# Mixing 512 own tokens in one pass, with other homes for some products and loads

**Profiler page.** How to read it: one execution, slowest core, us unless ns; L and a number is a source line. 1 busy time by engine, 2 the same in 40 slices (tenths; PEclk the granted TensorE clock), 3 DMA queues, 4 the chain that set the end, 5 groups by cost and what they waited for, 6 DMA issues and landing times. The chain is left out here.

```text
span 202.1 us, 2284 instructions; the slowest of 8 cores (189.2 to 202.1 us)
## 1 busy us (share of the span) xinstructions
PE 155.0 (77%) x646; PEld 104.6 (52%) x646; DVE 133.7 (66%) x283; ACT 132.3 (65%) x248; POOL 91.9 (45%) x54
## 2 busy tenths in 40 slices
PE   4899996952285344776889549879896989899993
PEld 4434642640163222652354235344586979698992
DVE  0040036679999999967999959999854814556430
ACT  2151677699999988873257405374558779797951
POOL 1009992059997894985866443544412000000000
PEclk9979995576559655559999975799999999999999
DMA  4997000000000000000000000000000000000001
GB/s 57 304 308 258 3 0 0 5 0 0 0 2 0 0 6 0 2 3 0 0 0 0 0 0 0 2 3 2 0 0 0 3 0 0 0 3 0 0 3 58
DMA packets 1976, 5.17 MB, mean 26 GB/s; under 512 B 227, under 2 KB 867, under 8 KB 1956
## 3 DMA queue, kind: packets, MB, share of 16 engines
q1 hardware_dynamic: 1956, 4.92, 8.2%
HBM read 4.66 MB, written 0.26 MB: 24 GB/s over the span
## 5 line engine op out<-in xcount | busy, mean ns | idle before, releaser
L555 POOL TENSOR_TENSOR U<-U,cs 128x1024 f32<-128x1024 f32 x16 | 37.7, 2360 | 25.6 <-DVE U L970 16.6
L547 POOL TENSOR_TENSOR EP<-EP,one_role 128x1024 f32<-128x1024 f32 x14 | 32.7, 2371 | 14.6 <-ACT EP L706 14.6
L1258 PE MATMUL PS<-U,M 128*128 128x512 f32 x64 | 32.7, 641 | 0.2 <-issue 0.2
L1258 PE MATMUL PS<-front_rounded,pick 96*128 96x256 f32 x64 | 21.4, 431 | 10.6 <-ACT cs L730 8.4
L625 ACT ACT_TABLE_LOAD x19 | 24.4, 1283 | 7.8 <-issue 4.9
L720 ACT ACTIVATE A<-front,a_neg 128x256 f32<-128x256 f32 x64 | 26.9, 498 | 3.2 <-DVE U L970 3.2
L730 ACT ACTIVATE cs<-PS 128x512 f32<-128x512 f32 x16 | 9.5, 592 | 24.5 <-PE PS L1258 22.4
L1258 PEld LDWEIGHTS PS<-front_rounded,pick 96*128 96x128 f32 x64 | 14.0, 249 | 21.6 <-issue 20.7
L1258 PE MATMUL PS<-fa,WH 128*128 128x256 f32 x160 | 22.9, 291 | 1.6 <-DVE fa_t L1044 1.1
L1258 PE MATMUL PS<-front,M 128*128 128x256 f32 (+2 forms) x32 | 14.7, 577 | 10.5 <-ACT front L670 5.0
L970 DVE TENSOR_TENSOR_SCAN U<-A,state,PS 128x256 f32<-128x256 f32 x32 | 21.3, 726 | 2.1 <-issue 1.9
(11 more groups left out here) (115 smaller groups left out, 219.7 us busy)
## 6 DMA issues: line engine op xcount, KB each, us to landing
U<-fmats SPq DMA_DIRECT2D x4, 640.0 KB, 10.5
M<-mats SPq DMA_DIRECT2D x1, 704.0 KB, 12.6
M<-mats SPq DMA_DIRECT2D x1, 360.0 KB, 6.8
x_extra<-extra SPq DMA_DIRECT2D x1, 256.0 KB, 4.6
x_own<-own SPq DMA_DIRECT2D x1, 256.0 KB, 4.6
outT<-EP SPq DMA_DIRECT2D x2, 128.0 KB, 1.8
w_in<-w_x SPq DMA_DIRECT2D x1, 128.0 KB, 4.4
t_rep<-rep SPq DMA_DIRECT2D x1, 128.0 KB, 12.0
```

Source lines behind the costliest of these rows:

```text
L547: ended(pool.tensor_tensor(EP[:, n % NE, :, :], EP[:, n % NE, :, :], FP.dx[:, :, :], ALU.mult), "P")
L555: ended(pool.tensor_tensor(u, u, c, ALU.mult), h)
L1258: return te.matmul(out, w, x, start=start, stop=stop, **kw)
```

**Old kernel.**

| what | value |
|---|---|
| median time | 204.84 us |
| span of the profiled execution, slowest core (core 3) | 202.1 us |
| spans of cores 0, 2, 4, 6 (first role) | 189.2, 189.2, 194.2, 193.5 us |
| spans of cores 1, 3, 5, 7 (second role) | 199.4, 202.1, 201.0, 200.3 us |
| busy on core 3 | TensorE 155.0, VectorE 133.7, ScalarE 132.3, GpSimd 91.9 us |
| VectorE busy, 50 to 80 us | 10.00, 9.94, 9.94 of each 10 us |
| TensorE busy, 160 to 190 us | 9.16, 9.07, 9.54 of each 10 us |

**Computes.**

```python
def mixing(x, W_in, conv_w, conv_b, W_xproj, W_dt, b_dt, A_log, D_param, W_out):
    x_b, z = jnp.split(x @ W_in, 2, axis=-1)
    xpad = jnp.pad(x_b, ((0, 0), (3, 0), (0, 0)))
    xc = conv_b
    for k in range(4):
        xc = xc + xpad[:, k:k + Tlen, :] * conv_w[:, k]
    xc = _silu(xc)
    proj = xc @ W_xproj
    delta_raw, B_in, C_in = proj[..., :8], proj[..., 8:24], proj[..., 24:]
    delta = jax.nn.softplus(delta_raw @ W_dt + b_dt)
    A_bar = jnp.exp(delta[..., None] * -jnp.exp(A_log))
    Bx = delta[..., None] * B_in[:, :, None, :] * xc[..., None]
    def step(h, ins):
        a_t, bx_t, c_t, xc_t = ins
        h = a_t * h + bx_t
        return h, jnp.einsum('bds,bs->bd', h, c_t) + D_param * xc_t
    ...
    return (ys * _silu(z)) @ W_out

def ffn(x, w1_w, w1_s, w2_w, w2_s, h1_w, h1_s, h2_w, h2_s, w3_w, w3_s):
    h = jax.nn.silu(_tlin(x, w1_w, w1_s)) * _tlin(x, w2_w, w2_s)
    h = jax.nn.gelu(_tlin(h, h1_w, h1_s), approximate=False)
    h = jax.nn.gelu(_tlin(h, h2_w, h2_s), approximate=False)
    return _tlin(h, w3_w, w3_s)

# x is (4, 1024, 128) f32, 256 inner channels, 16 states, 512 hidden
x = x + mixing(_layernorm(x), ...)
x = x + ffn(_layernorm(x), ...)
x = x + attention(_layernorm(x), ...)   # non-zero attention only for the first 16 tokens of a sequence
x = x + ffn(_layernorm(x), ...)         # same weights
```

**Patch.**

- The 512 own tokens are one front (M, 512 wide) and one mixing piece X with 16 passes of one state over 512 columns. Only the last state is scanned and multiplied with C in two halves (`scanh`, `gh`, both on VectorE). `keep`, `carried`, front N and the pairwise sums `pa` are gone.
- All 16 prefix products `V` are on GpSimd; before, `V7` and `V15` were on VectorE.
- Two small loads start from ScalarE's queue; the load of the own tokens waits for them.
- SiLU is Tanh(s/2), from the table set that also holds GELU; VectorE forms (tanh + 1) times the product (`mt`), and the factor 1/2 is folded into a column.
- The orders of all engines are new, the layers of both halves start after the mixing, the 8 fill matmuls on `mean_w` at the start become 2 and those in the lists (`warm`) are gone, and the PSUM banks are dealt anew.

```diff
-P.pad P.zero C.wh1 C.wh0 C.wh2 M.hist C.wl1 C.wl0 C.wh3 C.wl3 C.wl2 P.V0 P.V1 P.V2 P.V3 P.V4 P.V5 P.V6 P.V8 A.g0 P.V9 P.V11 A.g1
-P.V10 P.V12 P.V14 P.V13 A.g2 A.g3 A.g4 N.dl A.g5 N.dx A.g6 A.g7 B.g0 B.g1 B.g2 B.g3 B.g4 B.g5 B.g6 B.g7 B.ob A.ob
+P.zero P.pad M.hist C.wh0 C.wl0 C.wh1 C.wh2 C.wh3 C.wl2 C.wl3 C.wl1 P.V0 P.V1 P.V2 X.g0 P.V3 X.g1 P.V4 P.V5 X.g2 P.V6 X.g3 P.V7
+P.V9 X.g4 X.g5 P.V8 X.g6 X.g7 P.V10 X.g8 P.V11 X.g9 P.V12 X.g10 P.V13 X.g11 P.V14 X.g12 P.V15 X.g13 X.g14 A.ob B.ob
...
-        PREFIX_BANKS = (0, 4, 5)
-
-        FIRST_INPUT = bank(2).rearrange("p (s t) -> p s t", s=2)
-
-        def b_bank(g):
-
-            return 1 if g % 2 == 0 else 3
-
-        def c_bank(g):
-
-            return 3 if g % 2 == 0 else 1
+        PREFIX_BANKS = (4, 5)
+
+        def inputs(n):
+
+            return PS[:, 0:2, :] if n % 2 == 0 else PS[:, 2:4, :]
+
+        def b_bank(n):
+
+            return 1 if n % 2 == 0 else 3
+
+        def c_bank(n):
+
+            return 2 if n % 2 == 0 else 0
...
-        FM = Front(N2, x_own[:, :], (6, 7), True, own_mr, own_mc, for_own, for_own_r)
-        FN = Front(N2, None, (6, 7), True, own_mr, own_mc, for_own, for_own_r)
+        FM = Front(H, x_own[:, :], (6, 7), True, own_mr, own_mc, for_own, for_own_r)
         FP = Front(H, x_extra[:, :], (4, 5), False, for_prefix.take(H), for_prefix.take(DC - 1 + H), for_prefix, for_prefix_r)
         FS = Front(NT, x_extra[:, 0:NT], (4, 5), True, for_attention.take(NT), for_attention.take(NB * SEG), for_attention, for_attention_r)
 
-        FM.dr, FN.dr = own_mr[:, 0:N2], own_mr[:, N2:]
         FM.wide, FP.wide, FS.wide = H, H, NT
-        FM.normed, FM.c, FM.tap = own_mc[:, DC - 1:], own_mc[:, DC - 1:DC - 1 + N2], lambda k: own_mc[:, k:k + N2]
-        FN.c, FN.tap = own_mc[:, DC - 1 + N2:], lambda k: own_mc[:, N2 + k:N2 + k + N2]
+        FM.normed = FM.c = own_mc[:, DC - 1:]
+        FM.tap = lambda k: own_mc[:, k:k + H]
...
-        FFN = {"A": Ffn(memory_a, (6, 7)), "B": Ffn(memory_b, (1, 2), (0, 3)), "S": Ffn(memory_s, (4, 5))}
-        A_WIDE = Ffn(memory_a, (6, 7), (4, 5))
+        FFN = {"A": Ffn(memory_a, (0, 1), (2, 3)), "B": Ffn(memory_b, (6, 7)), "S": Ffn(memory_s, (4, 5))}
+        B_WIDE = Ffn(memory_b, (6, 7), (4, 5))
...
             sp.dma_start(role_sb[:, :], role).then_inc(role_in, 16)
-            sp.dma_start(M[:, 0:P], mats[:, 0:P]).then_inc(ident_in, 16)
             sp.dma_start(taps_row, taps).then_inc(taps_in, 16)
             sp.dma_start(x_extra[:, :], extra).then_inc(extra_in, 16)
-            sp.dma_start(C[:, :], cols).then_inc(cols_in, 16)
             sp.dma_start(w_in[:, :], w_x).then_inc(wx_in, 16)
+            sp.wait_ge(ident_in, 16)
+            sp.wait_ge(cols_in, 16)
             sp.dma_start(x_own[:, :], own).then_inc(own_in, 16)
             sp.dma_start(M[:, P:FRONT_MATS], mats[:, P:FRONT_MATS]).then_inc(mats_in, 16)
             sp.wait_ge(arrived, 4)
...
-                def pa(h, p):
-
-                    pool.wait_ge(*G.after(f"{h}.g{p}"))
-                    u = U[:, (MIX[h].before + p) % NU, :, :, :]
-                    ended(pool.tensor_tensor(u[:, :, 0, :], u[:, :, 0, :], u[:, :, 1, :], ALU.add), h)
...
-                def g(h, p):
-
-                    pool.wait_ge(*S.after(f"{h}.cc{p}"))
-                    pool.wait_ge(*V.after(f"{h}.keep{p}" if h == "A" else f"{h}.scan{p}"))
-                    u = U[:, (MIX[h].before + p) % NU, :, :, :].rearrange("p d s t -> p d (s t)")
-                    c = cs[:, p % 2, :, :].rearrange("p s t -> p (s t)").unsqueeze(1).broadcast_to([P, DT, 2 * N2])
-                    ended(pool.tensor_tensor(u, u, c, ALU.mult), h)
+                def g(_, n):
+
+                    pool.wait_ge(*S.after(f"X.cc{n}"))
+                    pool.wait_ge(*V.after(f"X.scan{n}"))
+                    u = U[:, n % NU, :, :]
+                    ended(pool.tensor_tensor(u, u, cs[:, n % 2, :].unsqueeze(1).broadcast_to([P, DT, H]), ALU.mult), "X")
...
+            act.dma_start(M[:, 0:P], mats[:, 0:P]).then_inc(ident_in, 16)
+            act.dma_start(C[:, :], cols).then_inc(cols_in, 16)
...
-                def dec(h, p):
+                def dec(_, n):
 
                     tables("ln")
-                    act.wait_ge(*made(f"{FRONT_OF[h]}.dl"))
+                    act.wait_ge(*made("M.dl"))
                     act.wait_ge(*V.after("C.aneg"))
-                    if p >= NA:
-                        act.wait_ge(*V.after(f"{h}.scan{p - NA}"))
-                    elif h == "B":
-                        act.wait_ge(*V.after(f"A.scan{NP + p - NA}"))
+                    if n >= NA:
+                        act.wait_ge(*V.after(f"X.scan{n - NA}"))
                     for d in range(DT):
-                        for s in range(2):
-                            n = 2 * p + s
-                            ended(act.activation(A[:, (MIX[h].before + p) % NA, d, s, :], FRONT[FRONT_OF[h]].dl[:, d, :], ACT.Exp, scale=a_neg[:, d, n:n + 1]), h)
-
-                def cc(h, p):
-
-                    act.wait_ge(*E.after(f"{h}.C{p}"))
-                    if p >= 2:
-                        act.wait_ge(*G.after(f"{h}.g{p - 2}"))
-                    elif h == "B":
-                        act.wait_ge(*G.after(f"A.g{NP + p - 2}"))
-                    c = bank(c_bank(MIX[h].before + p)).rearrange("p (s t) -> p s t", s=2)
-                    ended(act.activation(cs[:, p % 2, :, :], c, ACT.Copy), h)
+                        ended(act.activation(A[:, n % NA, d, :], FM.dl[:, d, :], ACT.Exp, scale=a_neg[:, d, n:n + 1]), "X")
+
+                def cc(_, n):
+
+                    act.wait_ge(*E.after(f"X.C{n}"))
+                    if n >= 2:
+                        act.wait_ge(*made(f"X.g{n - 2}"))
+                    ended(act.activation(cs[:, n % 2, :], bank(c_bank(n)), ACT.Copy), "X")
...
-                    tables("silu")
+                    tables("gelu")
                     F, m = FFN(q, k // MT), k % MT
                     act.wait_ge(*E.after(f"{q}.gp{k}"))
                     act.wait_ge(*E.after(f"{q}.vp{k}"))
-                    ended(act.activation(F.t[:, m, :], F.slot[m % 2], ACT.Silu, scale=col("s1", m)), q)
+                    act.wait_ge(*V.after("C.half"))
+                    ended(act.activation(F.t[:, m, :], F.slot[m % 2], ACT.Tanh, scale=half_s1[:, m:m + 1]), q)
...
-                def u(h, p):
-
-                    dve.wait_ge(*E.after(f"{h}.B{p}"))
-                    dve.wait_ge(*made(f"{FRONT_OF[h]}.dx"))
-                    if p:
-                        dve.wait_ge(*V.after(f"{h}.scan{p - 1}"))
-                    elif h == "B":
-                        dve.wait_ge(*V.after(f"A.scan{NP - 1}"))
-                    dx = FRONT[FRONT_OF[h]].dx
-                    b = bank(b_bank(MIX[h].before + p)).rearrange("p (s t) -> p s t", s=2)
-                    for d, to in enumerate((FIRST_INPUT, b)):
-                        ended(dve.tensor_tensor(to, dx[:, d, :].unsqueeze(1).broadcast_to([P, 2, N2]), b, ALU.mult), h)
-
-                def scan(h, p):
-                    dve.wait_ge(*S.after(f"{h}.dec{p}"))
-                    dve.wait_ge(*V.after(f"{h}.u{p}"))
-                    if p >= NU:
-                        dve.wait_ge(*E.after(f"{h}.sum{p - NU}"))
-                    elif h == "B":
-                        dve.wait_ge(*E.after(f"A.sum{NP + p - NU}"))
-                    elif p == 0:
+                        ended(dve.scalar_tensor_tensor(e, e, 1.0, bank(PREFIX_BANKS[n % 2]), ALU.mult, ALU.mult,
+                                                       accum_out=state[:, n, d:d + 1]), "P")
+
+                def u(_, n):
+
+                    dve.wait_ge(*E.after(f"X.B{n}"))
+                    dve.wait_ge(*made("M.dx"))
+                    if n >= 2:
+                        dve.wait_ge(*V.after(f"X.scan{n - 2}"))
+                    if n:
+                        dve.wait_ge(*S.after(f"X.cc{n - 1}"))
+                    elif R.first:
+                        for d in range(DT):
+                            dve.wait_ge(*V.after(f"S.su{d}"))
+                            dve.wait_ge(*V.after(f"S.sg{d}"))
+                    ended(dve.tensor_tensor(inputs(n), FM.dx[:, :, :], bank(b_bank(n)).unsqueeze(1).broadcast_to([P, DT, H]), ALU.mult), "X")
+
+                def before(n, d):
+
+                    return 0.0 if R.first else state[:, n, d:d + 1]
+
+                def scan(_, n):
+                    dve.wait_ge(*S.after(f"X.dec{n}"))
+                    dve.wait_ge(*V.after(f"X.u{n}"))
+                    if n >= NU:
+                        dve.wait_ge(*E.after(f"X.sum{n - NU}"))
+                    elif n == 0:
                         for part in range(WPARTS):
                             dve.wait_ge(*S.after(f"C.rest{part}"))
+                    if not R.first:
+                        dve.wait_ge(*V.after(f"P.acc{n}"))
+                    for d in range(DT):
```

(99 more changed lines are left out.)

278 lines of the change are left out of this document (121 added, 157 removed).

**Effect.** The kernel now needs 13.1% more time.

The median went from 205.24 us (203.2 to 207.3, four runs) to 231.24 us (229.0 to 231.5, four runs): a ratio of 1.131, 95% interval 1.124 to 1.139. The first view is the list of cores after the change: span and mean granted TensorE clock.

A forecast was written before the change was run, and what follows sets the result against it. Second-role cores were taken as the bound, by VectorE in the mixing, then TensorE: about 7 us less mixing work, 6 us more front, layers starting near 137 us, last product near 197 against 199. Predicted 202 us, range 195 to 208.5.

The forecast's parts named there:

- the slowest cores are those of the second role: Whole kernel: second-role cores, which add prefix states to their own mixing, set the time; no first-role cost was given.
- Last input of the mixing near 48 us: Second role's front, 512 wide before any mixing: 6 us more matmul products, 1 us back from loads; was 43 us.
- The scans go from 42 to 38 us: VectorE in the second role's mixing: 64 scans of 256 columns become 30 of 512 and 4 of 256.
- VectorE ends near 131 us: End of VectorE's stretch in the second role's mixing: near 131 us instead of 142.
- 7 us less work: VectorE in the second role's mixing: scans 42 to 38 us, moved prefix products 2.4 us, copies 1.3 us.
- the layers' pieces that no longer cut in: VectorE in the second role's mixing: the first half's layer pieces no longer interrupt it; no size given.
- GpSimd with 73 us of products tight, but not the bound: GpSimd in the mixing: 31 large products of 2.36 us, 73 us in a stage of some 83.
- Layers start near 137 us: TensorE in the second role: all 56 us of layer work start after the mixing; about 10 us ran during it.
- Last product near 197 us: End of TensorE's work in the second role: near 197 us against 199, with some 6 us of bubbles.
- About six of 19 table loads go, mostly hidden: Table loads of 1.28 us: about six go; 16 VectorE products of 0.45 us are added; both mostly hidden.
- A gain of 2 to 3 us: Whole forecast: last product near 197 us against 199; faster by over 2% was given 0.41.
- The rival named: TensorE at half clock in the wider front: 12 us, not 6, time about 209 us; slower overall 0.18.

**Why the prediction was wrong.**

202 us was predicted (195 to 208.5), 231.2 us measured.

**The step that failed.** It said "the slowest cores are those of the second role", and reasoned about those alone. That was so before (199.4 to 202.1 us, against 189.2 to 194.2), but the change rewrites both roles' programs, and a margin of 8 us (202.1 against 194.2) is small beside stretches of 33 to 77 us that are laid out anew. The first role went from a mean of 191.5 to 225.8 us in the profiled executions (193.6 to 224.2 over all that are compared), and the terms of the forecast held no cost for it at all.

**The main cause: in the first role the one-pass form puts the whole 512-wide front ahead of the first scan, and takes the first half's layer work from beside the scans.** The second role has prefix work up to its first scan whatever the own front does, so its first scan moved only from 49.1 to 51.2 us; the first role has none, its front lies bare, and its first scan moved from 41.6 to 59.9. When the kernel before got only this schedule in its first role (same tiling, same SiLU, same loads), its first-role cores took 210.2 to 214.9 us instead of 189.2 to 194.2: 20 of the 34 us (17 of 31 over all the executions compared). Between the weights and the first scan it cost 8.7 us (32.8 to 41.5), and the changed kernel with the old orders of front and mixing took the same 41.5 us; behind the last scan it cost 9.1 us (77.1 to 86.2). Part of this cost comes by way of the clock, whose mean grant went from 0.91 to 0.86.

**The rest of the 34 us.**

| part | us in the first role | shown by |
|---|---|---|
| schedule of the form | +19.4 | put alone into the kernel before |
| start to the weights | +3.3 | programs swapped: weights at 7.7 instead of 12.0 us, so the placement costs 4.3 and the rest of the start gains 1.0 |
| new orders up to the first scan | +6.4 | old orders of front and mixing put back: 47.9 to 41.5 us (of the front alone: 43.7) |
| rest of the mixing | +3.1 | difference; see below |
| SiLU by Tanh | -11.9 | Silu put back: 100.9 instead of 89.0 us behind the last scan; by the spans of its fastest execution only -8 |
| rest behind the last scan | +14.7 | difference (100.9 against 86.2 us with Silu), some 11 if SiLU is -8; not isolated |

They add up to 35.0 us, as they must, since two of them are differences. The loads and fill matmuls are not a row of their own: with the old ones put back the first scan of the changed kernel came 3.7 us earlier (59.9 to 56.2), and how this overlaps with the row of the orders was not tried.

The rest of the mixing is seen in the trace, but was not tried alone. VectorE idles for 9.6 instead of 3.0 us of it on core 0, 5.4 us of that waiting for TensorE; and four small operations of the small piece (the 64 columns that feed the attention) take 6.4 us longer than the 0.2 to 0.3 us that their like take, on all four cores (the last section shows why). On the second role, which has no small piece, the mixing became shorter. That these two ate the saving of the wide scans in the first role is read from the trace, not shown by a run.

What the 11 to 15 us behind the mixing are stays open in part. The lower clock is one piece of it: cores 2 and 4 took 92.6 us there and cores 0 and 6 85.5, with the same program, and TensorE was granted 0.51 of its clock on core 4 from 140 to 150 us and 1.00 on core 0, so 3.6 us of the mean and 7 us of the slowest core go with it. The attention's result is followed by the end after 26.2 to 26.3 us on 24 cores of six kernels, so the end goes by the attention's result. Putting the own residuals ahead of the attention made it 11 us slower (233.8 against 223.0 us), with TensorE at 1.2 GHz for 30 us. Moving the small piece's layers up made it 27 us slower (250.2), as the mixing went from 73.9 to 104.8 us. So the kernel is sensitive both ways, and no order that restores it was found; the tail's order that the kernel before got with the schedule was not tried in the changed kernel.

**What held in the second role, and what held by luck.** Each step as predicted, then measured on core 3:

- Last input of the mixing near 48 us: 46.2 us.
- The scans go from 42 to 38 us: VectorE was busy with them for 42.6 us before and 39.4 after, so they saved 3 us and not 4.
- VectorE ends near 131 us: the last scan ended at 124.9. The terms given with numbers (inputs 5 us later, 7 us less work, from 142 us) make 140, not 131; the other 9 us were left to the layers' pieces that no longer cut in, without a number. From the first scan to the last the stretch fell by 19.1 us (92.8 to 73.7): the terms that had been given numbers (scans, moved prefix products, copies, and the input products, some of which now stand ahead of the first scan) fell by 8.3 us net, the pieces of the half's end, its layers and the second front by 4.8, and the idle time by 6.1 (7.3 to 1.2).
- GpSimd with 73 us of products tight, but not the bound: busy 68.3 of 73.7 us, and VectorE was fuller (72.5).
- Layers start near 137 us: 136.1. This is luck: the last scan came 6 us sooner than predicted and the first layer product 11.2 us behind it, where 6 were reckoned.
- Last product near 197 us: 191.9. The layers' 56 us and 6 us of bubbles from 137 on make 199, and not 197; from 136.1 us they took 55.8.
- About six of 19 table loads go, mostly hidden: eleven went (19 to 8). With Silu put back there are 18 loads again, and the second role took 202.7 us instead of 196.7, so the loads lay on the path, 6 us of it, net of the added products.
- A gain of 2 to 3 us: it was 4.0 us in the mean of the four cores (200.7 to 196.7). This too is luck: with Silu put back the role takes 202.7 us, 2 us more than before the change. So in these orders the mixing and the rest of the edit gave nothing net, and the whole gain came from the term that was put down as mostly hidden.

**The rival named** was the half clock from 30 us, with 209 us. It did not come there: the granted clock from 30 to 40 us was 1.00 on core 3, where it had been 0.50. The time went past the range by a way that was not on the list.

**What to carry to other kernels.**

Where cores run different programs and the slowest of them counts, sum the change for each program; a role that is 5% shorter has no room to spare when the same edit reorders it. Ask what fills the time ahead of the first scan and beside the last ones: here a wide pass saved operations, but in the role with nothing else to do it showed its whole front and tail, 17 to 20 us. A chain of short dependent pieces should stay spread out in a list that is taken in order: moved up, it held the scans (mixing 73.9 to 104.8 us). And a table load that looks hidden can still lie on the path: try the term alone before you put it at nothing.

**What the hardware showed that was not expected.**

**The program placed second behind the branch starts 4.5 to 5.2 us late.** With the second role's program first, the first role's ScalarE began at 7.06 us and the second's at 2.68; with them swapped, 2.59 and 7.91. That the distance does it is an inference; the runs show the placement. TensorE (8.20 us) and VectorE (7.73 us) of the first role started their own work late in the same way in the changed kernel.

**A small VectorE operation can be held for the length of a GpSimd product.** Core 4 after the change, VectorE and GpSimd side by side:

```profile
97.89 2.36 POOL L527 TENSOR_TENSOR U<-U,cs 128x1024 f32<-128x1024 f32 x1 [1.29 <-DVE U L933]
97.90 2.41 DVE L1016 CAST one_role_rounded<-one_role 128x64 fp32r<-128x64 f32 x1
...
100.34 0.23 DVE L1021 TENSOR_TENSOR one_role_rounded<-one_role,one_role_rounded 128x64 fp32r<-128x64 f32 x1
```

The cast of 64 columns started 10 ns behind the product, took 2.41 us and ended when the product did; the like-sized operation behind it took 0.23 us. A second case, a few operations on:

```profile
104.31 2.36 POOL L527 TENSOR_TENSOR U<-U,cs 128x1024 f32<-128x1024 f32 x1 [4.06 <-DVE U L933]
104.38 0.47 DVE L1042 SCALAR_TENSOR_TENSOR one_role<-PS,both_s,one_role 128x64 f32<-128x64 f32 x2
104.78 1.95 DVE L1047 CAST one_role_rounded<-one_role 128x64 fp32r<-128x64 f32 x1
```

Two products that read PSUM (`PS`) ran beside the GpSimd product at their usual pace, 0.47 us for both; the cast behind them, which reads SBUF alone, was held until the product's end. In the mixing of the four first-role cores such holds added 0 us before the change, 2.0 us with the one-pass schedule alone, and 6.4 us after it (four operations). Scans, which read one operand from PSUM, kept their 1.2 us beside GpSimd. The Trainium skill, in "SBUF — State Buffer", section "SBUF: two separate sides", says that VectorE and GpSimd share a pair of ports under an exclusive lock, held for the whole instruction, for some kinds of VectorE operations; this trace agrees, 2.41 beside 2.36 us.

**TensorE's granted clock differs with the order of work, and between cores with one order.** From 140 to 170 us it was 0.89 on core 4 in one order and 0.50 in another that only let the own sums and residuals go first, with TensorE busy 24.9 and 23.3 of the 30 us. In the 11 us before the clock fell, TensorE was busy for 8.2 and waited 2.5 us on end for VectorE. In the changed kernel, with one program, the grant from 140 to 150 us was 1.00 on cores 0 and 6 and 0.50 to 0.51 on cores 2 and 4, and these two were 7 us longer behind the mixing. What sets the clock was not tried.
